# Best and marks of a landmark part, one tick later on VectorE

## What was changed

VectorE's best and marks of parts 0 and 1 of the first batch element move from ticks 9 and 10 to ticks 10 and 11, those of the second from ticks 11 and 12 to 12 and 13. TensorE's products and ScalarE's copies stay in ticks 9 to 12. In a tick, VectorE does half_maxima first, then norm2 (tick 10) or shifts (tick 13), then the landmark work.

```diff
                 if lm and p is not None:
-                    if t in (9, 10):
-                        lm_best(c, 2 * p, t - 9)
-                        lm_mark(c, 2 * p, t - 9)
-                    elif t in (11, 12):
-                        lm_best(c, 2 * p + 1, t - 11)
-                        lm_mark(c, 2 * p + 1, t - 11)
+                    if t in (10, 11):
+                        lm_best(c, 2 * p, t - 10)
+                        lm_mark(c, 2 * p, t - 10)
+                    elif t in (12, 13):
+                        lm_best(c, 2 * p + 1, t - 12)
+                        lm_mark(c, 2 * p + 1, t - 12)
```

## What the kernel has to compute

```python
route = jnp.einsum('bhnd,bhmd->bhnm', q, centroids) * scale   # 64 landmarks
_, topk_idx = jax.lax.top_k(route, kl)                        # kl = 4
...
attn = jax.nn.softmax(jnp.einsum('bhqd,bhkd->bhqk', q * scale, k), axis=-1)
ctx = jnp.einsum('bhqk,bhkd->bhqd', attn, v).transpose(0, 2, 1, 3).reshape(b, s, d)
x = _layernorm(x + ctx @ Wo.T + bo, g1, be1)
h = jax.nn.gelu(x @ W1.T + bf1, approximate=False)
h = jax.nn.gelu(h @ W2.T + bf2, approximate=False)
return _layernorm(x + h, g2, be2)
```

## Baseline

| what | value |
|---|---|
| time, median of 3 (lowest to highest) | 2546.75 us (2542.88 to 2546.98) |
| the profiled execution: time, span | 2549.05 us, 2547.2 us |
| busy share of TensorE, VectorE, ScalarE, GpSimd | 88%, 60%, 56%, 15% |
| chain that ended last: TensorE, ScalarE, VectorE | 66%, 12%, 11% |
| granted TensorE clock, mean | 0.967 |

### Its profile

The page is one execution under the profiler, slowest core; times in us unless marked ns, Lnnn a source line. Parts: engine busy times, 40 slices in busy tenths (PEclk is TensorE's granted clock), DMA queues, the critical chain, the costliest instruction groups (busy, mean ns, idle before and its releaser), DMA issues.

```text
span 2547.2 us, 62125 instructions
## 1 busy us (share of the span) xinstructions
PE 2241.9 (88%) x23744; PEld 1697.7 (67%) x23744; DVE 1528.5 (60%) x4075; ACT 1438.9 (56%) x2457; POOL 378.5 (15%) x332
## 2 busy tenths in 40 slices
PE   2757899999999899999999899999999999989986
PEld 2635666776667676777667766776667666666664
DVE  4143577556765577566775577656775567666552
ACT  0031476556665566556665566655675467666664
POOL 0020022011210122001220122101220112110101
PEclk9857999999999999999999999999999999999997
DMA  3302533445434533445345444444445334344441
GB/s 99 96 1 69 144 116 115 127 126 147 122 120 140 146 106 117 135 132 153 107 124 149 126 117 123 137 136 137 118 124 144 102 108 128 115 125 138 146 133 53
DMA packets 196043, 305.50 MB, mean 120 GB/s; under 512 B 19992, under 2 KB 139864, under 8 KB 195400
## 3 DMA queue, kind: packets, MB, share of 16 engines
q1 hardware_dynamic: 195768, 301.64, 40.4%
HBM read 202.78 MB, written 98.79 MB: 118 GB/s over the span
## 4 chain that ended last, share of the span: by engine, by line
PE 66%; ACT 12%; DVE 11%; issue 6%; DMA 2%; SPq 1%; DVEq 0%; POOL 0%; ACTq 0%; POOLq 0%
PE pB L631 10%; PE pA L627 8%; PE pA L500 7%; PE pB L500 7%; PE pS L550 7%; PE pL L647 6%; PE pC L585 4%; ACT pt L1026 4%; PE pA L505 3%; PE pS L572 3%; PE pL L673 3%; ACT r L1026 2%; DVE mx L1393 1%; DVE lms L1464 1%; ACT lms L1026 1%
## 5 line engine op out<-in xcount | busy, mean ns | idle before, releaser
L1393 DVE TENSOR_REDUCE mx<-pS 70x4 f32<-70x280 f32 x1024 | 410.1, 440 | 170.0 <-PE pS L550 166.4
L1026 ACT ACTIVATE g<-pA,bf1c 128x280 f32<-128x280 f32 x512 | 246.2, 493 | 417.9 <-PE pA L627 417.1
L1026 ACT ACTIVATE pt<-pS,lncount 70x560 f32<-70x560 f32 x512 | 369.3, 721 | 179.7 <-PE pS L572 176.9
L631 PE MATMUL pB<-g,effn 128*128 128x280 f32 x1024 | 352.1, 435 | 5.4 <-ACT g L1026 3.2
L1405 DVE COPY cxd<-pC 128x140 f32<-128x140 f32 x512 | 154.0, 301 | 285.7 <-PE pC L585 281.8
L627 PE MATMUL pA<-y,effn 128*128 128x280 f32 x1024 | 319.7, 404 | 1.4 <-DVE y L1425 1.1
L550 PEld LDWEIGHTS pS<-ks,qs 127*70 127x70 f16 x4096 | 211.1, 115 | 126.1 <-DVE mx L1393 53.9
L550 PE MATMUL pS<-ks,qs 127*70 127x70 f16 x4096 | 255.4, 202 | 44.5 <-DVE mx L1393 31.0
L572 PE MATMUL pS<-qs,ks 128*70 128x140 f16 x2048 | 214.2, 226 | 41.1 <-ACT pt L1026 37.9
L572 PEld LDWEIGHTS pS<-qs,ks 128*70 128x70 f16 x2048 | 160.9, 112 | 125.7 <-ACT pt L1026 62.9
L585 PE MATMUL pC<-pt,vtok 128*32 128x70 f32 x8192 | 231.9, 231 | 6.0 <-issue 2.0
(11 more groups left out here) (196 smaller groups left out, 3789.5 us busy)
## 6 DMA issues: line engine op xcount, KB each, us to landing
patches<-x_in SPq DMA_DIRECT2D x48, 784.0 KB, 6.9
sumsd<-cxd SPq DMA_DIRECT2D x64, 560.0 KB, 3.0
effn<-effn_in SPq DMA_DIRECT2D x64, 514.0 KB, 3.7
kd<-kh SPq DMA_DIRECT2D x192, 140.0 KB
qd<-qh SPq DMA_DIRECT2D x192, 140.0 KB
ks<-kd SPq DMA_DIRECT2D x64, 420.0 KB, 4.3
qs<-qd SPq DMA_DIRECT2D x128, 210.0 KB, 3.4
cx<-sumsd SPq DMA_DIRECT2D x64, 280.0 KB
```

The costliest lines, as they stand in the source:

```text
L631: last = mm(pB[:, hf, 0:HC], ef(f, "w2", k * D, (k + 1) * D), halves(g[:, k, :])[:, hf], start=(k == 0), stop=(k == FCH - 1), skip_group_c ...
L1026: return nc.scalar.activation(out_, in_, f, **kw)
L1393: V.tensor_reduce(mx[:, b // 4, 4 * hf:4 * hf + 4, b % 4], pS[0:NT, hf, 0:HC].rearrange("p (h t) -> p h t", h=4), AX, ALU.max)\
```

## On the chip

Faster: a run takes 1.7% less time than it did.

| | before | after |
|---|---|---|
| time, median (lowest to highest) | 2546.86 us (2542.88 to 2548.15) | 2501.65 us (2501.26 to 2504.36) |
| ratio, 95% interval | 1 | 0.9827 (0.981 to 0.9844) |
| span of the profiled execution | 2547.2 us | 2500.0 us |

The kernel became 45.2 us faster; between the two profiled executions the span differs by 47.2 us. The number of instructions is the same, 62125. The mean granted clock is 0.967 in both, so the clock is no part of it.

What follows compares the result with a forecast made beforehand. TensorE, 88% busy, was taken as the bound, held up by VectorE; 1.3 us less 0.2 us, 1.1 us in 32 bodies, is 35 us, about three quarters of it 27 us, giving 2520 us, range 2502 to 2540.

Steps and rivals of the forecast that it cites:

- Cause and sign: Ticks 9 to 13: VectorE's wait for same-tick score copies holds up TensorE; chance of faster by over 0.2% 0.83, slower 0.07.
- neither the new order nor GpSimd's later mask: Experiments' rival, no chance given: emptied tick 9, part behind tick 13's shift and later mask bring the gain, not the wait.
- the bodies: Whole kernel: MAX8 occurs 320 times, ten a body, so 32 bodies gain 1.1 us, 35 us.
- The gain of a body: Shown body: 0.42 us of idle time and some 0.24 us in each of about four ticks removed, 1.3 us in all.
- a new wait in tick 14: A part behind tick 13's shift makes the maxima of tick 14 later; 0.2 us taken off.
- Three quarters of the sum: Whole kernel: about three quarters of 35 us reach the end, 27 us, since other waits take some back.
- The list of waits that the prediction used: Whole span before: VectorE's waits for scores sum to 126.2 us, TensorE's for the maxima to 31.0 us.
- The mask: GpSimd's mask comes a tick later but still ahead of its transposes in ticks 13 and 16.

## Afterwards

### Why the prediction was right about the cause and short on the size

**Cause and sign: borne out.** A tick is a numbered step of a body, in which TensorE makes the scores of one batch element. The prediction said that in ticks 9 to 13 TensorE is held up by VectorE, which waits for the copy of the landmark scores of the same tick, to find and mark the best of them, ahead of the row maxima that TensorE needs before its next scores. The gain lies in ticks 10 to 13; tick 9 took 2.72 us before and after. That wait, with the work behind it, is the main cause of the 45.2 us: when VectorE, in the new order, was made to wait again for the copy made in the same tick, the kernel took 2544.27 us, against 2501.65 us without and 2546.86 us before. When the old order was kept and only the copy came earlier in the tick (TensorE making the landmark scores ahead of the hidden layers), it took 2505.56 us. With the second of the two batch elements alone moved, it took 2528.29 us, some two fifths of the gain. So neither the new order nor GpSimd's later mask made the difference, but what the maxima have to wait behind.

**What has a price is the wait and the work behind it, taken together.** With the waits kept and the best and marks of all but one row tile of each part left out, VectorE idled 161.1 us for the copies instead of 126.2, and yet the kernel took 2517.40 us. With that work moved to the next tick instead of left out, it took 2551.94 us, because VectorE then came out of one wait with more to do than the next tick held: one of its ticks rose to 3.08 us.

**The time: at the edge.** The forecast was 2520 us with a range of 2502 to 2540; 2501.65 us lies a third of a microsecond below it. Four terms of the sum were off, three of them too small a gain and one (the bodies) too large:

- The gain of a body was put at 1.3 us before deductions, from one idle time of 0.42 us and some 0.24 us a tick by which the scores were drawn out. Measured from tick start to tick start, ticks 9 to 14 fell from 14.33 to 12.63 us, 1.70 us a body. This is the step that failed most: TensorE's rows show only part of the hold as idle time, since the recorded time of the matmuls ahead of a hold covers its start (rows below). TensorE's busy time fell too, from 2241.9 to 2217.7 us, for the same 23744 matmuls. The Trainium skill, in Perfetto Trace Analysis, section Tensor Engine Instruction (MATMUL, LD_WEIGHTS), says that the end of a matmul in a profile is computed and not observed; the 24.2 us of busy time lost here with the same matmuls agree with reading TensorE by its starts.
- 0.2 us a body was taken off for a new wait in tick 14, since a part now stands behind the shift in tick 13. It measured nothing: tick 14 went from 1.70 to 1.68 us. The maxima of that tick do start late, 1.00 us after their scores in the body shown (1490.52 to 1491.52), but TensorE's tick is no longer for it.
- The bodies were counted as 32, from 320 MAX8 instructions (VectorE's best), ten a body. Four of them belong to the unit ahead of the first and have no expert scores that could be held up, so 28 gain.
- Three quarters of the sum were expected to reach the end. All of it did: the span outside these ticks was 2146 us before and after. 28 times 1.70 us is 47.5 us, and the profiled spans differ by 47.2 us.

**Where to read the hold.** In the body shown, TensorE's landmark scores and the scores that follow them, kernel before:

```profile
1508.67 0.73 PE L673 MATMUL pL<-klm,qxf 128*128 128x135 f32 x4
...
1509.82 0.56 PEld L550 LDWEIGHTS pS<-ks,qs 127*70 127x70 f16 x8 [0.62 <-DVE mx L1393]
```

and the landmark scores after:

```profile
1483.79 0.73 PE L673 MATMUL pL<-klm,qxf 128*128 128x135 f32 x4
```

From start to start it is 1.15 us before (1508.67 to 1509.82) and 0.57 us after (1483.79 to 1484.36): a hold of 0.58 us, of which the matmuls show 0.42 us as idle time, since the 0.73 us that the landmark row is recorded for outlast those 0.57 us. Over the whole span, instructions that the weight loads and matmuls of the scores (L550) waited for, us in total and times, kernel before:

```profile
  DVE mx L1393: 84.9, 202
```

and after:

```profile
  DVE mx L1393: 29.8, 92
```

Loads and matmuls stand idle side by side (0.62 and 0.42 us for the same maxima at 1509.82), so these sums count some of the time twice, and their difference of 55.1 us is not the size of the gain. The list of waits that the prediction used gives TensorE's matmuls alone. These fell from 31.0 to 9.4 us, less than half of the 47.2 us of span, and so understate it. Part of the rest is in the busy time of the score matmuls, 255.4 us before and 241.5 us after.

**The mask: right.** GpSimd's mask comes a tick later, and TensorE's transposes of it do not wait. In the body shown in the timeline, the masks run from 1487.22 and 1491.87 for 1.01 us each, and the transposes begin at 1490.16 and 1496.59. These are the rows after:

```profile
1487.22 1.01 POOL L1271 TENSOR_SCALAR chosen<-lms 112x320 bf16<-112x320 f32 x1 [7.51 <-DVE lms L1464]
...
1490.16 0.43 PE L686 MATMUL pL<-ident,chosen 112*64 112x112 bf16 x5
...
1491.87 1.01 POOL L1271 TENSOR_SCALAR chosen<-lms 112x320 bf16<-112x320 f32 x1 [3.64 <-DVE lms L1464]
...
1496.59 0.43 PE L686 MATMUL pL<-ident,chosen 112*64 112x112 bf16 x5
```

The first mask is done 1.93 us ahead of its transpose, so it could not have come another full tick of 2.06 us later without a wait.

### What to carry to other kernels

On an engine that works through its queue in order, as VectorE does here, put work whose input is made late in a pipeline step behind the next step's urgent work, not ahead of it; here that was worth 1.7 us in each of 28 bodies and cost no instruction. Before splitting such work, add up wait, work and what the next step holds: time lost in one step's wait is missing in the next. With one row tile kept behind the wait, moving the rest to the next step gave 2551.94 us where leaving it out gave 2517.40. To size a hold of TensorE, measure from the start of one step's first matmul to the next, and count only the bodies that have both sides of the wait.

### What was not expected of the hardware

That VectorE keeps its order was expected; how much it costs shows in the kernel before. It stood idle for 2.44 us ahead of a best although the scores for the maxima behind it had been issued 0.9 us before the idle time ended (1507.17 against 1508.07), and it took these maxima only after the marks. The Trainium skill, in Perfetto Trace Analysis, section Tensor Engine Instruction (MATMUL, LD_WEIGHTS), calls VectorE, ScalarE and GpSimd, unlike TensorE's execution queue, "strict FIFO" (first in, first out); this trace agrees, with maxima begun 2.16 us after their scores.

What surprised was how much of TensorE's hold hides in its busy time: of 47.2 us of span saved, 24.2 us came out of time in which matmuls are counted as busy, and its busy share even rose from 88% to 89%.
